# Written-out expert loops and four banks for the inner values in a chain of attention and mixture layers

### What does this kernel compute?

```python
# first layer: every row goes to its two best experts
xe = jnp.zeros((E, cap + 1, D), x.dtype).at[experts, pos_safe].set(xf[tokens])[:, :cap]
h = jax.nn.silu(jnp.einsum('ecd,edf->ecf', xe, W1)) * jnp.einsum('ecd,edf->ecf', xe, W3)
ye = jnp.einsum('ecf,efd->ecd', h, W2)
yp = ye[experts, jnp.minimum(pos_safe, cap - 1)]
out = jnp.zeros((T, D), x.dtype).at[tokens].add(wk[:, None] * yp)
...
# last layer
xin = jnp.einsum('tec,td->ecd', dispatch, xt)
h = jnp.einsum('ecd,edf->ecf', xin, fc1_w) + fc1_b[:, None, :]
h = jax.nn.gelu(h, approximate=False)
eout = jnp.einsum('ecf,efd->ecd', h, fc2_w) + fc2_b[:, None, :]
```

### Which lines change?

The loop of two passes is gone in both stages: every engine's instructions for the 16 units are written out, each wait against a constant, so that TensorE, ScalarE and VectorE run from the eighth unit into the ninth as from any other. The last stage's inner values use four banks instead of two (`a_banks`). ScalarE runs the stage's activation once on a single column before the rows come in. GpSimd's marker operation for each unit (`waited`, `turn`) is gone.

```diff
-    UC = U * CH
-    assert UC % 2 == 0 and UC >= 4 and EB % U == 0
     TOT = EB * CH
+    A = c["a_banks"]
     NS = EB * T * P
     glu = "w3" in c
     b1, b2 = "b1" in c, "b2" in c
-    units = [(u, sum(chunks[:q]), chunks[q]) for u in range(U) for q in range(CH)]
+    units = [(e, sum(chunks[:q]), chunks[q]) for e in range(EB) for q in range(CH)]
...
-        psT, psA, psY = ps("psT", [P, 2, 512]), ps("psA", [P, 2, 512]), ps("psY", [P, 2, 512])
+        psT, psA, psY = ps("psT", [P, 2, 512]), ps("psA", [P, A, 512]), ps("psY", [P, 2, 512])
...
+            for e in range(U):
+                load_w(e)
...
-            with sp.Fori(0, EB // U - 1) as i:
-                for u in range(U):
-                    at = lambda a: a[bass.ds(i * U + (U + u), 1)].rearrange(
-                        "o p f -> p (o f)" if len(a.shape) == 3 else "o p j f -> p (o j) f")
-
-                    sp.wait_ge(y_free, i * UC + ((u + 1) * CH + 2))
-                    sp.dma_start(xs[:, u], at(slots_in)).then_inc(x_in[u], 16)
-                    load_w(at, u)
+            for e in range(U):
+                sp.dma_start(xs[:, e], slots_in[e]).then_inc(x_in[e], 16)
+            for e in range(U, EB):
+                sp.wait_ge(y_free, (e - U + 1) * CH)
+                sp.dma_start(xs[:, e % U], slots_in[e]).then_inc(x_in[e % U], 16)
+                load_w(e)
...
-            with act.Fori(0, EB // U) as i:
-                a = Tally(N, i)
-
-                def turned(k):
-
-                    tiles = units[k][2]
-                    act.wait_ge(t_full, i * UC + (k + 1))
-
-                    act.wait_ge(b_full, i * N + (k + 1) * J)
-                    src, dst = psT[:, k % 2, 0:tiles * P], xsT[:, k % 2, 0:tiles * P]
-                    if c.get("scale") is None:
-                        nc.scalar.copy(dst, src).then_inc(t_free, 1)
-                    else:
-                        nc.scalar.activation(dst, src, ACT.Identity, bias=c["bias"], scale=c["scale"]).then_inc(t_free, 1)
-
-                turned(0)
-                turned(1)
-                for k, (u, _, tiles) in enumerate(units):
-                    for j in range(J):
-                        if j == 0:
-
-                            act.wait_ge(y_full, i * UC + (k + 1))
-                        act.wait_ge(a_full, a.take() + (2 * J + 1))
-                        nc.scalar.activation(h[:, k % 2, j, 0:tiles * P], psA[:, j % 2, 0:tiles * P], c["act"],
-                                             bias=b1s[:, u, j:j + 1] if b1 else 0.0).then_inc(a_free, 1)
-                    if k + 2 < UC:
-                        turned(k + 2)
-                a.end()
+            nc.scalar.activation(waited[:], m.ones[:, 0:1], c["act"])
+
+            def turned(k):
+                tiles = units[k][2]
+                act.wait_ge(t_full, k + 1)
+                if k >= 2:
+                    act.wait_ge(b_full, (k - 1) * J)
+                src, dst = psT[:, k % 2, 0:tiles * P], xsT[:, k % 2, 0:tiles * P]
+                if c.get("scale") is None:
+                    nc.scalar.copy(dst, src).then_inc(t_free, 1)
+                else:
+                    nc.scalar.activation(dst, src, ACT.Identity, bias=c["bias"], scale=c["scale"]).then_inc(t_free, 1)
+
+            turned(0)
+            turned(1)
+            for k, (e, _, tiles) in enumerate(units):
+                if k >= 2:
+                    act.wait_ge(y_full, k - 1)
+                for j in range(J):
+                    n = k * J + j
+                    act.wait_ge(a_full, n + 1)
+                    nc.scalar.activation(h[:, k % 2, j, 0:tiles * P], psA[:, n % A, 0:tiles * P], c["act"],
+                                         bias=b1s[:, e % U, j:j + 1] if b1 else 0.0).then_inc(a_free, 1)
+                if k + 2 < TOT:
+                    turned(k + 2)
...
-            pe.sem_inc(t_free, 2)
-            pe.sem_inc(a_free, 2)
-            pe.sem_inc(a_full, 2 * J)
-            if glu:
-                pe.sem_inc(b_free, 2)
-                pe.sem_inc(b_full, 2 * J)
-            pe.sem_inc(y_free, 2)
-            pe.sem_inc(y_full, 2)
-            with pe.Fori(0, EB // U) as i:
-                a = Tally(N, i)
...
+            def hidden(k):
+                e, first, tiles = units[k]
+                u, w = e % U, tiles * P
+                if first == 0:
+                    pe.wait_ge(w_in[u], 16 * nw * (e // U + 1))
+                pe.wait_ge(t_free, k + 1)
+                x = xsT[:, k % 2, 0:w]
+                for j in range(J):
+                    n = k * J + j
+                    if n >= A:
+                        pe.wait_ge(a_free, n - A + 1)
+                    pe.matmul(psA[:, n % A, 0:w], w1[:, u, j * P:(j + 1) * P], x, start=True, stop=True).then_inc(a_full, 1)
+                    if glu:
+                        if n >= 2:
+                            pe.wait_ge(b_free, n - 1)
+                        pe.matmul(psB[:, n % 2, 0:w], w3[:, u, j * P:(j + 1) * P], x, start=True, stop=True).then_inc(b_full, 1)
+
+            def outputs(k):
+                e, first, tiles = units[k]
+                pe.wait_ge(b_free, (k + 1) * J)
+                if k >= 2:
+                    pe.wait_ge(y_free, k - 1)
...
+            turn(0)
+            turn(1)
+            hidden(0)
+            for k in range(TOT):
+                if k + 2 < TOT:
+                    turn(k + 2)
+                if k + 1 < TOT:
+                    hidden(k + 1)
+                outputs(k)
...
+            for k, (e, first, tiles) in enumerate(units):
+                if glu and k + 1 < TOT:
+                    gate(k + 1)
+                p, u = k % 2, e % U
+                dve.wait_ge(y_full, k + 1)
+                if k >= 2:
+                    dve.wait_ge(returned[p], 16 * (back0[p] + k // 2 * per[p]))
...
-            def give_back(k):
-                u, first, tiles = units[k]
+            for k, (e, first, tiles) in enumerate(units):
+                pool.wait_ge(y_free, k + 1)
                 for t in range(tiles):
-                    pool.indirect_dma_start(results, bass.IndirectOffsetOnAxis(ap=home[:, u, first + t:first + t + 1], axis=0),
+                    pool.indirect_dma_start(results, bass.IndirectOffsetOnAxis(ap=home[:, e % U, first + t:first + t + 1], axis=0),
                                             ys[:, k % 2, t], None, bounds_check=2 * NT * P - 1, oob_is_err=False
                                             ).then_inc(returned[k % 2], 16)
-
-            pool.sem_inc(turn, 1)
-            with pool.Fori(0, EB // U) as i:
-                for k in range(UC):
-                    pool.wait_ge(turn, i * UC + (k + 1))
-                    pool.wait_ge(y_free, i * UC + (k + 3))
-
-                    nc.gpsimd.tensor_tensor(waited[:], m.ones[:, 0:1], m.ones[:, 0:1], ALU.mult).then_inc(turn, 1)
-                    give_back(k)
...
-        routed_experts(nc, m, "L0f", dict(back=back, w1=d["L0_ffn_W1"], w3=d["L0_ffn_W3"], w2=d["L0_ffn_W2"], act=ACT.Silu, U=4, chunks=[3, 2],
+        routed_experts(nc, m, "L0f", dict(back=back, w1=d["L0_ffn_W1"], w3=d["L0_ffn_W3"], w2=d["L0_ffn_W2"], act=ACT.Silu, U=4, chunks=[3, 2], a_banks=2,
...
-                                          act=ACT.Gelu, scale=m.col("L3_ffn_ln2_w"), bias=m.col("L3_ffn_ln2_b"), U=8, chunks=[2],
+                                          act=ACT.Gelu, scale=m.col("L3_ffn_ln2_w"), bias=m.col("L3_ffn_ln2_b"), U=8, chunks=[2], a_banks=4,
```

More of the change, by code:

```diff
@@ L2458, in routed_experts @@
         b_full, b_free = (sem("b_full"), sem("b_free")) if glu else (a_full, a_free)
-        turn = sem("turn")
         y_full, y_free = sem("y_full"), sem("y_free")
@@ L2466, in routed_experts @@
         nw = 2 + glu + b1 + b2
-        N = UC * J
         slots_in = slots.rearrange("(e p t) d -> e p t d", p=P, t=T)
@@ L2472, in _, with load_w @@
             clear_last(m, sp)
-            def load_w(e, u):
-                sp.dma_start(w1[:, u], e(c["w1"])).then_inc(w_in[u], 16)
+            def load_w(e):
+                u = e % U
+                sp.dma_start(w1[:, u], c["w1"][e]).then_inc(w_in[u], 16)
                 if glu:
-                    sp.dma_start(w3[:, u], e(c["w3"])).then_inc(w_in[u], 16)
+                    sp.dma_start(w3[:, u], c["w3"][e]).then_inc(w_in[u], 16)
                 if b1:
-                    sp.dma_start(b1s[:, u], e(c["b1"])).then_inc(w_in[u], 16)
+                    sp.dma_start(b1s[:, u], c["b1"][e]).then_inc(w_in[u], 16)
                 if b2:
-                    sp.dma_start(b2s[:, u], e(c["b2"]).broadcast_to([P, D])).then_inc(w_in[u], 16)
-                sp.dma_start(w2[:, u], e(c["w2"])).then_inc(w_in[u], 16)
-            for u in range(U):
-                load_w(lambda a: a[u], u)
+                    sp.dma_start(b2s[:, u], c["b2"][e].broadcast_to([P, D])).then_inc(w_in[u], 16)
+                sp.dma_start(w2[:, u], c["w2"][e]).then_inc(w_in[u], 16)
+            for e in range(U):
+                load_w(e)
```

(75 more changed lines are left out.)

### What did one profiled run look like?

One profiled execution on the slowest core, in us unless ns is written; L12 is line 12 of the kernel. 1 busy time (PEld: TensorE's weight loads), 2 busy tenths in 40 slices (PEclk: granted clock), 3 DMA queues, 4 the chain that ended last, 5 costly groups with the idle time before them and its releaser, 6 DMA issues. The chain is left out here.

```text
span 1279.7 us, 26365 instructions
## 1 busy us (share of the span) xinstructions
PE 1073.0 (84%) x8602; PEld 744.3 (58%) x8602; DVE 699.7 (55%) x3354; ACT 600.8 (47%) x1506; POOL 498.8 (39%) x783
## 2 busy tenths in 40 slices
PE   5999788799969999989996868994779999961983
PEld 4778565587725666664443655993644444541773
DVE  7667375233368776645465642115658888754012
ACT  3555466323257766624321432442644666631553
POOL 4767427133447565423003555551020000067343
PEclk9999799799979999998997975997876999975887
DMA  9789811131099950001660024662040222015533
GB/s 246 231 227 177 185 37 51 51 125 52 23 155 121 164 96 1 2 21 36 141 126 1 2 78 140 195 187 72 31 143 24 67 68 60 22 29 169 141 93 104
DMA packets 138791, 124.60 MB, mean 97 GB/s; under 512 B 14015, under 2 KB 112737, under 8 KB 138665
## 3 DMA queue, kind: packets, MB, share of 16 engines
q1 hardware_dynamic: 129624, 107.82, 36.7%
q0 software_dynamic: 7168, 12.83, 3.0%
q10 hardware_dynamic: 1872, 2.37, 0.5%
HBM read 88.12 MB, written 37.70 MB: 98 GB/s over the span
## 5 line engine op out<-in xcount | busy, mean ns | idle before, releaser
L998 ACT ACTIVATE L_Z<-L_Z,L_nmx 128x154 f32<-128x154 f32 x256 | 105.2, 412 | 47.9 <-DVE L_nmx L1071 47.7
L3592 DVE CUSTOM_DVE_ANT_0 L3s_masked<-L3s_psS,L3s_trilw 128x512 f32<-128x512 f32 (+3 forms) x256 | 109.8, 486 | 24.0 <-PE L3s_psS L3419 23.5
L347 POOL TENSOR_TENSOR L_Z<-L_Z,L_mx 128x512 f32<-128x512 f32 x84 | 87.6, 1043 | 63.9 <-DVE L_mx L722 62.0
L3547 ACT ACTIVATE L3s_E<-L3s_psT 128x512 f32<-128x512 f32 (+1 forms) x192 | 87.6, 529 | 49.2 <-PE L3s_psT L3432 49.0
L887 POOL TENSOR_TENSOR L_Z<-L_Z,L_rin 128x488 f32<-128x488 f32 x64 | 64.1, 1001 | 67.2 <-DVE L_rin L1079 67.2
L912 PE MATMUL L_psS<-L1k_G,L_xnT 128*128 128x462 f32 x192 | 84.7, 539 | 4.8 <-DVE L_nmx L1071 3.5
L722 DVE CUSTOM_DVE_ANT_0 L_Z<-L_psS,L_Z 128x154 f32<-128x154 f32 x256 | 63.4, 313 | 31.1 <-PE L_psS L403 28.6
L1071 DVE CUSTOM_DVE_ANT_0 L_Z<-L_psS,L_mask 128x154 f32<-128x154 f32 x256 | 67.7, 311 | 11.9 <-PE L_psS L912 9.4
L578 ACT ACTIVATE L_E<-L_psT 128x512 f32<-128x512 f32 x84 | 46.2, 596 | 53.7 <-PE L_psT L416 53.6
L1089 DVE COPY L_PT<-L_psT 122x512 f32<-122x512 f32 x64 | 43.7, 683 | 38.5 <-PE L_psT L922 38.2
L3389 POOL COPY L3s_VG<-L3s_V 128x236 f32<-128x236 f32 x16 | 6.1, 386 | 149.5 <-PE L3s_psO L3443 148.2
(11 more groups left out here) (638 smaller groups left out, 2812.1 us busy)
## 6 DMA issues: line engine op xcount, KB each, us to landing
L_Z<-in_fside_Bx16xSxS SPq DMA_DIRECT2D x16, 1232.0 KB, 7.1
L2f_w<-in_L_ffn_W SPq DMA_DIRECT2D x39, 256.0 KB, 3.4
slotsL<-empty SPq DMA_DIRECT2D x1, 8320.5 KB, 75.1
L3f_w<-in_L_ffn_fc_w SPq DMA_DIRECT2D x32, 256.0 KB, 4.1
L0f_w<-in_L_ffn_W SPq DMA_DIRECT2D x24, 256.0 KB, 3.9
L1m_cb<-comb_rows SPq DMA_DIRECT2D x6, 1024.0 KB, 10.1
L3s_QS<-q_parts SPq DMA_DIRECT2D x144, 32.0 KB
L3s_KS<-k_parts SPq DMA_DIRECT2D x48, 96.0 KB
```

What stands on the lines that cost most here:

```text
L347: nc.gpsimd.tensor_tensor(Z[:, t % NZ, h, 0:KM_], Z[:, t % NZ, h, 0:KM_], top.broadcast_to([P, HG, KM_]), ALU.subtract).then_inc(z_ready, 1)
L998: last = nc.scalar.activation(Z[:, t % 2, h], Z[:, t % 2, h], ACT.Exp, scale=-1.0, bias=nmx[:, t % 2, h:h + 1], accum_out=sums[:, t % 2, h ...
L3547: nc.scalar.activation(E[:, g.par, h, EO[group[0]]:EO[group[0]] + wd], psT[:, k, 0:wd], ACT.Exp).then_inc(t_free, 1)
L3592: last = nc.vector.tensor_tensor_reduce(masked[:, k, at:at + wd], psS[:, k, at:at + wd], trilw[:, S - wd:S], 1.0, LOW, ALU.add, ALU.max, m ...
```

### How long did it take before?

| what | before |
|---|---|
| time, median of 3 runs | 1276.97 us (1274.73 to 1278.73) |
| the profiled execution's own span | 1279.7 us |
| TensorE busy | 1073.0 us, 84% |
| VectorE busy | 699.7 us, 55% |
| ScalarE busy | 600.8 us, 47% |
| GpSimd busy | 498.8 us, 39% |
| first stage's units on TensorE | about 229 to 346 us of the span |
| last stage's units on TensorE | about 1184 to 1261 us of the span |

### Did it help?

Change in run time: -1.3%.

The changed kernel took 1263.42 us in the median of 4 runs (1258.8 to 1264.22), the kernel before 1277.85 us in the median of 4 (1274.73 to 1280.37). The ratio is 0.9871, 95% interval 0.983 to 0.9912. A later comparison gave 1264.22 us against 1277.73 us, 0.9884 (0.9838 to 0.993). The profiled execution has a span of 1261.9 us, and 25896 instructions in place of 26365.

The account below looks back on a forecast made before the run. TensorE was taken to set the pace where the change acts; 13.8 us from the last stage and 3.8 us from the first make 17.6 us, giving 1259.5 us, range 1255 to 1265 us.

Parts of the forecast that it names:

- Four banks: Last stage: inner products no longer stop for ScalarE to free a bank; unit 4.15 to 3.75 us, 14 x 0.40 = 5.6 us.
- The break between the passes of the last stage: Last stage, first store to ninth: 38.70 us for eight pitches of 4.15 leaves 5.5 us, to be gained.
- The head of the last stage: Table load of 1.28 us between turns and copy, a second followed by waits for banks: about 2.2 us in both.
- GpSimd's markers: Removing GpSimd's marker operations gains about 0.5 us at the tail of each of the two stages.
- The first stage: Break about 2 us of idle TensorE, head one load of 1.28 us, tail 0.5: 3.8 us; inner banks stay two.
- The sum: Last stage 13.8 us and first stage 3.8 us, all expected to reach the kernel's end: 17.6 us.
- The two ways to the other side: Written-out streams arriving late, 0.7 us in each of 32 units, giving 1282 us; or GpSimd's stores setting the pitch.
- the milder one: GpSimd's two stores of a unit set its pitch instead of TensorE; only breaks and heads are won, near 1265 us.
- Written-out streams that arrive late: Streams twice as long hold up each of 32 units by 0.7 us; 22 us eat the gain, time 1282 us.

### Why was the prediction right?

The prediction was 1259.5 us with a range of 1255 to 1265 us, and the kernel took 1263.42 us. The main cause of the gain is that TensorE, which sets the pace, no longer stops for banks and table loads in the last stage: from the stage's first turns to the end it went from 96.1 to 82.1 us, 14.0 us, and in the first mixture stage from 128.8 to 124.0 us, 4.8 us. The mechanism was right in its main terms. Two smaller ones were not: the markers were worth about 1 us less than forecast, and a slow clock at the first stage's head, which had no term, up to 1.4 us more, so that the sum owes some of its fit to luck.

- **Four banks, forecast 5.6 us over 14 pitches, from 4.15 to 3.75 us each.** Right in mechanism and size: the pitch fell to 3.73 us. With the banks put back to two and all else kept, it was 4.19 us; with four banks in the old loop, 3.73 us. The old loop with four banks gained 8.2 us in the stage, since four banks also shorten the loop's break from 5.5 to 3.8 us.
- **The break between the passes of the last stage, forecast 5.5 us.** Right: 38.70 us from the first store to the ninth became 29.85, of which eight pitches explain 3.4, so 5.5 for the break. What makes it up was not said in the forecast. With four banks in the old loop the break is 3.8 us, and the traces divide it. Draining TensorE's queue at that place in written-out code costs 0.7 us. A table load between the ninth unit's inner products and their activation, with nothing else queued, costs about 0.8 us. A load between the turns and their copy, which held up the inner products, costs 1.3 us, and products at a lower granted clock (0.63) 1.1 us. The loop's branch and counters cost TensorE nothing: the ninth unit's turns came 3.57 us behind the start of the seventh's outputs with the loop and without.
- **The head of the last stage, forecast 2.2 us.** It gave 2.5 us (11.54 to 9.03 us from the first turns to the first store). That a load of 1.28 us stands between turns and copy was right. But it isn't the activation put ahead of the rows that removes it: without that activation the stage took the same 82.1 us. The load belonged to the loop's entry, and the one for the activation is hidden behind 3.5 us of inner products. The activation ahead of the rows is worth nothing that these runs can show.
- **GpSimd's markers, forecast 0.5 us at each tail.** Mis-sized: 0.14 us at the last one (21.19 to 21.05 us from the last store but one to the end), less than profiles without a marker differ there, and nothing at the first one (13.75 to 13.90 us from its last store but one to the next stage). GpSimd's next transfer starts 1.2 us behind the start of VectorE's store with the marker and without, so the marker ran inside a delay.
- **The first stage, forecast 3.8 us.** It gave 4.8 us, and 4.2 by a second profile of the changed kernel. The load was there with 1.4 us (2.91 to 1.54 us from the first turns to the first inner products). The term that was left out is the clock: with a stop of 0.23 us instead of 1.58 us before its first inner products, they ran at half rate for a shorter time, and it was 6.83 us from the first inner products to the next turns instead of 8.28. The break was worth 2.1 us (56.56 to 54.50 us from the first store to the ninth), as forecast. With this stage alone put back into its loop, that stretch was 56.55 us again.
- **The sum, forecast 17.6 us, was 18.8 in the two traces**, and 14.4 between the medians, with a ratio whose interval, 0.983 to 0.9912, means 11 to 22 us; a later comparison gave 13.5 us between the medians. The parts outside both stages varied from 1047.7 to 1060.5 us between profiles in which they were the same code; so the 4 us by which the median lies above the forecast are within what the unchanged parts vary. That they do come from there is not shown.
- **The two ways to the other side.** The time alone doesn't exclude the milder one, which would have ended near 1265 us; the stretches do. Written-out streams that arrive late would show as stops in the middle of the stage; TensorE was busy for 52.00 of 52.00 us there. GpSimd as the pace: its two stores take 2.55 us of a unit of 3.73 us. With one small operation more in each unit, waited for, the pitch stayed at 3.73 us, and with seven it rose to 4.9 us: the bound is real and was not reached.

### What carries over to other kernels?

Where two engines hand banks back and forth in order, look at what else the draining engine does between: here one copy of 0.56 us stood ahead of the activations, and two more banks took 0.4 us out of each of 14 pitches. A loop's entry costs more than its branch, which took nothing here: at both passes' heads ScalarE loaded a table on the path, and the stop of 1.9 us on TensorE was followed by 4 us at a granted clock of 0.63 and 4 us at 0.51. The straight code had neither, and with a unit's products queued on TensorE two loads cost nothing. And where TensorE waits for rows at a known time, unused products can keep its clock up: 20 of them, which ended as the last stage's rows came, took 2.1 us off the 9.03 us from the first turns to the first store. With 18, which ended 1.45 us before the rows, it was 8.68 us, within what this stretch varies without any.

### What was not expected of the hardware?

- A switch of function on ScalarE in the middle of the pipelined stage, two loads of 1.28 us, cost 0.00 us. A copy whose input was there followed the load's start by 1.3 us (1184.39 to 1185.68 in the kernel before). The Trainium skill, page "ScalarE: Activation LUTs", section "What ACT_TABLE_LOAD costs", gives 1283 ns for the load, which agrees, and a drain of 1380 ns behind it, which no trace here shows: the load was followed by the copy at once.
- With 18 unused products on TensorE ahead of the last stage's rows, a stop of 1.45 us was followed by a granted clock of 0.67 in the four us of the inner products. With 20 products there was no stop before the rows and one of 0.44 us behind them, and the clock stayed at 1.00. In the first stage a stop of 1.15 us, with 7 products before it, left it at 1.00 as well.
- The first indirect transfer of a unit started 0.77 us after the store was done, each further one 0.30 us after the one before. Seven small operations on GpSimd took 1.84 us.
- The parts of the kernel that weren't changed differed by up to 12.8 us between profiles.
